# Cross attention in a decoder kernel: two orders of work changed on VectorE and ScalarE

**Profile.** One profiled execution on the slowest core, in us unless ns is written; L12 is line 12 of the kernel. 1 busy time (PEld: TensorE's weight loads), 2 busy tenths in 40 slices (PEclk: granted clock), 3 DMA queues, 4 the chain that ended last, 5 costly groups with the idle time before them and its releaser, 6 DMA issues. The chain is left out here.

```text
span 1743.1 us, 36395 instructions
## 1 busy us (share of the span) xinstructions
PE 1512.0 (87%) x12020; PEld 1145.7 (66%) x12020; DVE 1348.1 (77%) x3290; ACT 1199.2 (69%) x3064; POOL 1077.4 (62%) x1410
## 2 busy tenths in 40 slices
PE   5999997689999858847999999999999999998565
PEld 3666665467777747725777777777777777776232
DVE  3777774768878658757888889889889888985685
ACT  3777774445555467537888778878888877875585
POOL 2445454247776647568677777767767777760387
PEclk9999999889999979968999999999999999999555
DMA  7200000053333100000000000000000000000000
GB/s 194 68 2 2 2 2 2 1 94 98 102 89 98 57 1 1 1 1 1 2 2 2 1 2 2 2 2 1 2 2 2 2 2 2 2 2 1 5 22 23
DMA packets 39545, 38.94 MB, mean 22 GB/s; under 512 B 7065, under 2 KB 27521, under 8 KB 39233
## 3 DMA queue, kind: packets, MB, share of 16 engines
q1 hardware_dynamic: 39360, 36.63, 8.1%
HBM read 34.39 MB, written 2.23 MB: 21 GB/s over the span
## 5 line engine op out<-in xcount | busy, mean ns | idle before, releaser
L1286 POOL TENSOR_TENSOR e_rs<-e_ssm,minus_half 128x8 f32<-128x8 f32 x192 | 330.1, 1719 | 16.0
L1460 ACT ACTIVATE e_prob<-psum,e_neg_max 128x256 f32<-128x256 f32 x512 | 236.0, 473 | 148.3 <-DVE e_neg_max L1348 111.0
L1502 PE MATMUL psum<-e_w_part,e_nT_part 128*128 128x512 f32 x960 | 293.1, 425 | 15.1 <-ACT e_v L1490 11.1
L812 POOL TENSOR_TENSOR c_hid_part<-wg,c_hid_part 128x512 fp32r<-128x512 f32 x112 | 166.2, 1502 | 93.3 <-ACT c_hid_part L871 93.3
L1348 DVE TENSOR_REDUCE e_neg_max<-psum 128x2 f32<-128x512 f32 x256 | 163.7, 681 | 68.0 <-PE psum L1547 66.2
L1502 PEld LDWEIGHTS psum<-e_w_part,e_nT_part 128*128 128x128 f32 x960 | 164.8, 193 | 46.5 <-ACT e_v L1490 18.0
L1284 POOL TENSOR_SCALAR e_ssm<-e_ss 128x8 f32<-128x8 f32 x192 | 70.2, 366 | 186.2 <-DVE e_ss L1368 186.2
L1564 PE MATMUL psum<-ident,e_prob 128*128 128x128 f32 x1024 | 161.8, 281 | 9.8 <-DVE e_probT L1354 7.7
L367 ACT ACTIVATE a_prob<-psum,a_neg_max 128x128 f32<-128x128 f32 x512 | 139.7, 390 | 19.1 <-DVE a_neg_max L303 19.1
L1362 DVE TENSOR_SCALAR e_prob<-e_prob,e_rden 128x256 f32<-128x256 f32 x512 | 146.1, 349 | 4.5
L1564 PEld LDWEIGHTS psum<-ident,e_prob 128*128 128x128 f32 x1024 | 112.5, 141 | 44.1 <-issue 40.2
(11 more groups left out here) (265 smaller groups left out, 3721.0 us busy)
## 6 DMA issues: line engine op xcount, KB each, us to landing
c_wide<-comb_rows SPq DMA_DIRECT2D x32, 256.0 KB, 3.4
c_wide<-comb_rows SPq DMA_DIRECT2D x16, 224.0 KB, 3.0
c_wide<-comb_rows SPq DMA_DIRECT2D x16, 192.0 KB, 3.2
c_wide<-comb_rows SPq DMA_DIRECT2D x16, 160.0 KB, 3.0
ctx_tok<-in_ctx SPq DMA_DIRECT2D x4, 512.0 KB, 7.0
c_wide<-comb_rows SPq DMA_DIRECT2D x16, 128.0 KB, 3.2
out_dram<-f_xo SPq DMA_DIRECT2D x32, 64.0 KB, 1.6
x_tok<-in_x SPq DMA_DIRECT2D x4, 448.0 KB, 6.8
```

Source lines behind the costliest of these rows:

```text
L812: nc.gpsimd.tensor_tensor(hidp[1][:, n % PARTS], hid[:, n % RING], hidp[0][:, n % PARTS].bitcast(F32), ALU.subtract).then_inc(hl_s, 1)
L1286: nc.gpsimd.tensor_tensor(rs[:, c], ssm[:, c], K.half[:, 0:8], ALU.pow).then_inc(rs_s, 1)
L1460: last = nc.scalar.activation(prob[:, b4, h], score[odd][:, 256 * n:256 * n + 256], ACT.Exp, bias=neg_max[:, b4, h:h + 1], accum_out=den[: ...
L1502: last = nc.tensor.matmul(dst, nTp[m][:, i % 4, src], w_p[n][:, c0:c0 + 512], start=(k == 0), stop=(k == 2))
```

**Old kernel.**

| What | Before |
|---|---|
| time, median of 3 | 1744.05 us |
| the profiled execution: its time, its span in the trace | 1744.92 us, 1743.1 us |
| TensorE matmuls (PE) busy, whole span | 1512.0 us (87%) |
| VectorE (DVE) busy, whole span | 1348.1 us (77%) |
| ScalarE (ACT) busy, whole span | 1199.2 us (69%) |
| 1300 to 1400 us, inside cross attention: PE, DVE, ACT, POOL busy | 96.65, 88.73, 80.51, 74.05 us |
| the same 100 us: granted TensorE clock | 1.00 of full speed |

**Computes.**

```python
xn = layernorm(ctx, ln_x_g, ln_x_b)            # 128 rows of context
ln = layernorm(x, ln_l_g, ln_l_b)              # 128 rows of the sequence
q = heads(ln @ Wq)                             # 16 heads of 64
k, v = heads(concat([xn @ Wkv, ln @ Wkv], 1))  # 256 keys and values
sim = einsum(rmsnorm(q, qn_g) * 64 ** -0.5, rmsnorm(k, kn_g))
attn = softmax(where(mask, sim, -max))         # over 256 keys
x = layernorm(x + concat_heads(attn @ v) @ Wout + bout)
```

**Modification.** On VectorE, the scaling of an even chunk is moved behind the copy out of `tq_b` in the order of a slot, and it is issued three slots after its projection where it was two (chunk 4 in slot 1 of the next pass for slot 0, chunk 0 in slot 3 for slot 2, chunk 2 in slot 6 for slot 5). The normalised inputs `zn` are made in slot 5 for slot 4. On ScalarE, the first of the two copies of values in slot 2 stands after the first two exponentials of that slot and the second after the last two, where both stood at the slot's end; those of slot 5 stay.

```diff
--- before.py
+++ after.py
@@ -1367,15 +1367,6 @@
                         wait(dve, sq_s, i * NC + (c + 1))
                         nc.vector.tensor_reduce(ss[:, c], sq[:, c % 2].rearrange("s (h d) -> s h d", h=8),
                                                 AX, ALU.add).then_inc(ss_s, 1)
-                    c, i = chunk_at(s, 2, t)
-                    b = p if s >= 2 else (p - 3) % 2
-                    if c in ON_DVE and live(i, NB):
-                        wait(dve, rs_s, i * NC + (c + 1))
-                        wait(dve, raw_s, i * NC + (c + 1))
-                        nc.vector.tensor_tensor(qk[:, (i * NC + c) % RING].rearrange("s (h d) -> s h d", h=8),
-                                                qk[:, (i * NC + c) % RING].rearrange("s (h d) -> s h d", h=8),
-                                                rs[:, c].unsqueeze(2).to_broadcast([S, 8, DH1]), ALU.mult
-                                                ).then_inc(qk_s, 1)
                     c, i3, b3 = QK_AT.get(s), t - 3, (p - 3) % 2
                     if c in TQ_DVE and live(i3, NB):
                         wait(dve, tq_p, i3 * NC + (c + 1))
@@ -1385,6 +1376,14 @@
                         nc.vector.tensor_scalar(dst, tq_b[:].rearrange("p (c s) -> p c s", c=4),
                                                 K.colsx[:, 4:5] if c < 2 else K.qg[:], None, ALU.mult
                                                 ).then_inc(tq_d, 1)
+                    c, i = chunk_at(s, 3, t)
+                    if c in ON_DVE and live(i, NB):
+                        wait(dve, rs_s, i * NC + (c + 1))
+                        wait(dve, raw_s, i * NC + (c + 1))
+                        nc.vector.tensor_tensor(qk[:, (i * NC + c) % RING].rearrange("s (h d) -> s h d", h=8),
+                                                qk[:, (i * NC + c) % RING].rearrange("s (h d) -> s h d", h=8),
+                                                rs[:, c].unsqueeze(2).to_broadcast([S, 8, DH1]), ALU.mult
+                                                ).then_inc(qk_s, 1)
                     i, b = t, p
                     if s == 1 and live(i, NB):
                         nc.vector.bn_stats(bn[:, 0], K.CTX[:, i, :]).then_inc(stat, 1)
@@ -1393,7 +1392,7 @@
                         for n in range(2):
                             wait(dve, stat, i * 2 + (n + 1))
                             nc.vector.bn_aggr(mv[:, b, n], bn[:, n]).then_inc(agg, 1)
-                    if s == 4 and live(i, NB):
+                    if s == 5 and live(i, NB):
                         wait(dve, rst, i + 1)
                         wait(dve, n_p, i - 1)
                         for n, src in enumerate((K.CTX, K.X)):
@@ -1440,6 +1439,12 @@
                 wait(act, ss_s, i * NC + (c - 1))
                 nc.scalar.activation(sq[:, c % 2], qk[:, (i * NC + c) % RING], ACT.Square).then_inc(sq_s, 1)
 
+            def value_copy(i, b, n):
+                wait(act, v_p, i * 4 + (n + 1))
+                wait(act, pv_p, (i - 1) * 8)
+                src, c0 = V[n][0], V[n][1] - KV - INNER
+                nc.scalar.copy(v[:, b, src, c0:c0 + 512], proj[n % 2][:]).then_inc(v_c[n % 2], 1)
+
             def body(t, p):
                 i2, b2, i3, b3 = t - 2, p, t - 3, (p - 3) % 2
                 i4, b4, i5, i6, b6 = t - 4, p, t - 5, t - 6, p
@@ -1461,6 +1466,8 @@
                                                             ACT.Exp, bias=neg_max[:, b4, h:h + 1],
                                                             accum_out=den[:, b4, h:h + 1])
                             last.then_inc(ex, 1)
+                            for n in V_AT.get(s, ())[odd:odd + 1]:
+                                value_copy(i4, b4, n)
                     if s % 2 == 1 and live(i5, NB):
                         wait(act, pT_p, i5 * 8 + (s + 1))
                         wait(act, pv_p, i5 * 8 + (s - 3))
@@ -1482,12 +1489,9 @@
                         dst = qT[:, b3, half] if c < 2 else kT[:, b3, half, 1 if c < 4 else 0]
                         nc.scalar.activation(dst, tq_b[:].rearrange("p (c s) -> p c s", c=4), ACT.Copy,
                                              scale=K.colsx[:, 4:5] if c < 2 else K.qg[:]).then_inc(tq_a, 1)
-                    if live(i4, NB):
+                    if s % 2 and live(i4, NB):
                         for n in V_AT.get(s, ()):
-                            wait(act, v_p, i4 * 4 + (n + 1))
-                            wait(act, pv_p, (i4 - 1) * 8)
-                            src, c0 = V[n][0], V[n][1] - KV - INNER
-                            nc.scalar.copy(v[:, b4, src, c0:c0 + 512], proj[n % 2][:]).then_inc(v_c[n % 2], 1)
+                            value_copy(i4, b4, n)
             steps(NB, LAG, body)
 
         @block.tensor
```

**Effect.** About level: a run takes 0.12% less time than it did.

The kernel takes 1741.95 us (median of 20 runs, 1739.55 to 1743.91) where the kernel before takes 1744.23 us on the same chip: a ratio of 0.9988, with a 95% interval of 0.9983 to 0.9994. It is faster, by 0.12%, a sixth of the 14 us that were forecast; the prediction gave a change of under 0.2% a chance of 0.08. The profiled executions span 1741.0 us and 1743.1 us.

The account below looks back on a forecast made before the run. TensorE was taken to bound steady cross attention, busy 96.65 of 100 us. Of 0.76 us of stalls per pass 0.45 us would stay gained, about 14 us over 32 passes: 1744 - 14 = 1730 us, range 1719 to 1740 us.

Parts of the forecast that it names:

- 0.45 us kept in each of 32 passes: Steady cross attention: of 0.76 us of TensorE idle time freed per pass, 0.45 us stay, about 14 us over 32 passes.
- the term for the later scalings: VectorE's delayed scalings: five slots left before their transposes, so the delay costs nothing by itself.
- both stalls: TensorE's waits for the copy of chunk 0 (slot 1, 0.45 us) and first copy of values (slot 3, 0.31 us) go.
- The 0.31 us for the copy of values: Slot 3: chunk 2's product waits 0.31 us for the first copy of values, behind four exponentials; this should go.
- the 11.1 us of such idle time over the stage: Part of the stage's upper bound on the gain: at most 20.0 + 11.1 = 31.1 us.
- part of the gain is caught by the maxima: Slot 2's maxima can hardly come earlier; dependent copies and exponentials catch TensorE in slots 3 to 5, leaving 0.45 of 0.76 us.
- the 0.45 us wait for the copy of chunk 0: Slot 1: chunk 1's transposes wait 0.45 us for VectorE's copy, behind a 0.68 us scaling; starting 0.6 us earlier removes it.
- The route feared most: ScalarE stops between exponentials until the first product of values; waits cost 0.3 us a pass net, about 1754 us; slower: 0.05.

**Why the prediction was only partly right.**

The prediction was 1730 us, 14 us faster, from 0.45 us kept in each of 32 passes. The kernel became 2.3 us faster, and its steady pass 0.12 us slower.

**The main cause: VectorE's scaling of chunk 4 was moved onto GpSimd's scaling of chunk 5.** Over it, it takes 1.29 us instead of 0.68 in nearly every pass, and the maxima of slot 2 stand right behind it on VectorE; TensorE then waits 0.76 us in slot 3 for a copy of probabilities. With the change as made, a pass took 25.77 us and the kernel 1741.95 us. With only GpSimd's scaling cut to one head of eight, VectorE and ScalarE unchanged, the scaling took 0.68 us, a pass 25.15 us and the kernel 1723.1 us. With the scaling issued behind 0.6 us of statistics, so that it missed all but the last 0.13 us of GpSimd's, nothing left out, a pass took 25.17 us and the kernel 1727.1 us. The Trainium skill states the mechanism in the page "SBUF — State Buffer", section "Who interferes with whom": a VectorE instruction with two inputs in SBUF contends with a GpSimd instruction that reads SBUF, and the later one waits. The trace agrees in both orders: VectorE's scaling, begun 0.3 us into GpSimd's, grew from 0.68 to 1.29 us; where VectorE began first, in slot 3, GpSimd's grew from 1.04 to 1.38 us. It does not agree for GpSimd's power of 128x8 elements, which reads SBUF too: with VectorE's scalings issued two slots after their projection, behind the copy out of `tq_b`, chunk 4's began 0.16 us into a power (1311.76 us, in 1311.60 to 1313.27 us) and still took 0.68 us. There the measurement decides.

**The step that failed** was the term for the later scalings, which the prediction put at nothing: they have five slots left before their transposes, so their delay costs nothing by itself, and no work is added. The runs showed a price of 0.62 us a pass in its place, more than the 0.45 us that were to be kept. The deadline of the result was indeed far off. But an instruction also occupies VectorE where it now stands, and its length depends on what GpSimd does there. The trace of before had it, in the same slot 1:

```profile
1306.75 0.68 DVE L1368 TENSOR_REDUCE e_ss<-w_raw 128x8 f32<-128x512 f32 x1
1306.96 1.04 POOL L1291 TENSOR_TENSOR e_qk<-e_qk,e_rs 128x512 f32<-128x512 f32 x1
...
1307.35 0.28 DVE L1390 BATCH_NORM_STATS2 e_bn<-ctx_tok 128x6 f32<-128x128 f32 x1
```

The scaling was to be inserted between L1368 and L1390, at 1307.35 us, in the middle of GpSimd's 1306.96 to 1308.00 us. The statistics that stood there took 0.28 us, as they do where GpSimd scales nothing; the scaling did not keep its 0.68 us.

**That both stalls go was right.** No transposes of chunk 1 wait for the copy of chunk 0 in the steady pass, and no product of chunk 2 waits for the first copy of values.

**The 0.31 us for the copy of values was too small.** It was read from the idle time ahead of the matmul. With ScalarE's part alone the pass fell by 0.58 us and the kernel to 1727.2 us; the weight load of the same product had shown 0.55 us of idle time before. A product that waits for nothing starts about 0.25 us before the transposes ahead of it end in their row, so the 0.31 us left that out. For the same reason the 11.1 us of such idle time over the stage was no upper bound: 25 steady passes of 0.58 us are 14.5 us.

**That part of the gain is caught by the maxima was right, and more so than forecast.** With ScalarE's part alone, the 0.45 us wait for the copy of chunk 0 stays and the pass takes 25.07 us. With VectorE's part added but kept clear of GpSimd, that wait goes and the pass takes 25.15 to 25.17 us. From 1000 to 1500 us TensorE waits 8.9 us for that copy in the former; with both parts and the scaling behind the statistics it waits 8.9 us for copies of probabilities instead. Freeing TensorE in slot 1 brings the steady pass nothing, as VectorE reaches the maxima no sooner: 4.32 us after the sum of squares of slot 0 in the kernel before, 4.35 us with the scaling behind the statistics. So the estimate of 0.45 us a pass lies near the 0.48 (25.65 - 25.17) that are kept without the overlap, but by luck: they come from ScalarE's part alone. Both parts with the scaling behind the statistics (1727.1 us) are no faster than ScalarE's part by itself (1727.2 us). The account of the steady pass is -0.58 for ScalarE's part, +0.08 for VectorE's part in the absence of GpSimd, and +0.62 for the overlap: +0.12 us.

**The route feared most did not come.** ScalarE was not held up between the exponentials: its part alone gained 0.58 us a pass, and from 1000 to 1500 us its copies waited for a product of values once, 0.5 us. VectorE's part alone made the kernel slower, 1751.4 us.

**The first passes were not in the sum.** They gave some 6 us, and without them the change would have come out slower. The largest piece is one early pass, which fell from 25.5 to 20.7 us; with VectorE's part alone it took 20.8 us and with ScalarE's part alone 25.4 us, so VectorE's part gave it. The rest was not taken apart.

**What to carry to other kernels.**

Before an instruction of VectorE is moved, look in the trace at what GpSimd runs at the new place: the slack of the result says nothing about what the place costs. A collision is not removed by moving one victim away, since the next instruction of VectorE may move into its place (four normalisations grew from 1.14 to 1.97 us); move it so that the place is filled by an instruction that isn't held, here the statistics. Read a TensorE wait from the weight load as well as from the matmul, and try the parts of a change one by one: here one part carried the steady gain, and the other took it away. A bracket ahead of a matmul can leave out a part of the wait, here about 0.25 us.

**What the runs showed of the hardware that was not expected.**

- In its row the overlap costs 0.13 us less than a full wait. VectorE's scaling ended at 1303.78 us, 0.55 us after GpSimd's (1303.23 us), where it takes 0.68 us alone; in the other order GpSimd's ended at 1310.39 us, 0.91 us after VectorE's (1309.48 us), where it takes 1.04 us alone. Behind the statistics, the scaling began 0.13 us before GpSimd's ended (1290.23 against 1290.36 us) and took 0.68 us, none more. Rows of one engine overlap as well (in the kernel before VectorE's copy starts at 1304.83 us, the scaling ahead of it ends at 1304.91 us), so these rows do not show whether the two worked at once in that time.
- A VectorE instruction with one tensor input is held too: with the scalings two slots later, 31 normalisations of 128x256 fp32 took about 1.18 us where the median is 0.348 us. A reduction that began 0.3 us ahead of GpSimd's scaling and overlapped it (1301.89 us, in the kernel after) took 0.69 us, and GpSimd's 1.04 us: neither was held.
- GpSimd's power of 128x8 elements, which lasts 1.67 us, held nothing that these rows show: in the kernel after the normalisations of slot 1 (1300.81 to 1301.95 us) ran inside it (1300.44 to 1302.11 us) at 1.14 us for four, and in the run with the scalings two slots later all 31 scalings that lay wholly inside a power took 0.68 us.
